# Layer 0's zeros masked earlier, its late queries inside the first batch, output projections beside the maxima, and the quantised weights transposed during the choice

**Profile.** One profiled execution on the slowest core, in us unless ns is written; L12 is line 12 of the kernel. 1 busy time (PEld: TensorE's weight loads), 2 busy tenths in 40 slices (PEclk: granted clock), 3 DMA queues, 4 the chain that ended last, 5 costly groups with the idle time before them and its releaser, 6 DMA issues.

```text
span 650.2 us, 17700 instructions
## 1 busy us (share of the span) xinstructions
PE 574.2 (88%) x7075; PEld 375.2 (58%) x7075; DVE 435.5 (67%) x1201; ACT 300.2 (46%) x520; POOL 210.5 (32%) x329
## 2 busy tenths in 40 slices
PE   8799975799999978798998988898899899899893
PEld 6477732487466643456765564675466476466452
DVE  6688588775455378876747746676776776776771
ACT  3244420111444417425555663555486486475572
POOL 7418440311420030052026735202530530530563
PEclk9999986899999999899999999999899999999997
DMA  6690045003300000000001127002231231231220
GB/s 152 162 326 13 3 133 159 21 14 110 150 2 2 2 1 1 1 1 3 2 2 50 47 65 249 2 2 68 67 93 43 67 93 43 72 89 42 68 52 18
DMA packets 45330, 40.42 MB, mean 62 GB/s; under 512 B 13139, under 2 KB 36727, under 8 KB 45120
## 3 DMA queue, kind: packets, MB, share of 16 engines
q1 hardware_dynamic: 40320, 29.87, 15.1%
q0 software_dynamic: 3584, 8.76, 5.5%
q10 hardware_dynamic: 1344, 0.66, 0.4%
HBM read 30.71 MB, written 8.81 MB: 61 GB/s over the span
## 4 chain that ended last, share of the span: by engine, by line
PE 71%; DVE 15%; issue 5%; ACT 4%; DMA 3%; POOL 1%; ACTq 0%; DVEq 0%; POOLq 0%
PE psum L2083 8%; PE psum L2057 7%; PE psum L669 7%; PE psum L679 6%; PE psum L2067 5%; PE psum L730 5%; PE psum L646 3%; PE psum L588 3%; PE psum L740 2%; PE psum L982 2%; PE psum L1501 2%; DVE scr L1175 2%; PE psum L749 1%; DMA scr<-y_d,rowi 1%; PE psum L685 1%
## 5 line engine op out<-in xcount | busy, mean ns | idle before, releaser
L396 ACT ACTIVATE scr<-psum 128x1024 f32<-128x1024 f32 x64 | 65.5, 1024 | 97.6 <-PE psum L679 36.6
L1618 ACT ACTIVATE b1r<-big 128x512 f32 x160 | 87.9, 620 | 33.8 <-DVE be L1824 27.5
L512 DVE TENSOR_REDUCE Mp<-psum 128x8 f32<-128x1024 f32 x64 | 77.8, 1220 | 20.6 <-PE psum L691 10.0
L669 PE MATMUL psum<-scr 32*128 32x256 f32 x512 | 72.1, 400 | 9.5 <-ACT scr L396 4.0
L368 POOL TENSOR_TENSOR scr<-KT,hmask 128x256 f32<-128x256 f32 x64 | 37.5, 612 | 128.8 <-DVE scr L1420 42.3
L679 PE MATMUL psum<-Qa,scr 32*128 32x128 f32 x1024 | 74.5, 283 | 0.0
L588 PE MATMUL psum<-fill,identb 128*128 128x512 bf16 x242 | 64.0, 405 | 0.0
L679 PEld LDWEIGHTS psum<-Qa,scr 32*128 32x128 f32 x1024 | 62.1, 186 | 1.9 <-issue 1.1
L669 PEld LDWEIGHTS psum<-scr 32*128 32x128 f32 x512 | 45.1, 184 | 28.4 <-issue 16.9
L1977 DVE COPY scr<-psum 128x512 f32<-128x512 f32 x48 | 33.2, 692 | 37.7 <-PE psum L2067 37.5
L2067 PEld LDWEIGHTS psum<-ident,scr 128*128 128x128 f32 x232 | 24.6, 142 | 47.4 <-issue 25.9
(11 more groups left out here) (416 smaller groups left out, 1211.3 us busy)
## 6 DMA issues: line engine op xcount, KB each, us to landing
y_d<-scr SPq DMA_DIRECT2D x36, 130.0 KB
big<-in_L_ffn_W SPq DMA_DIRECT2D x2, 2048.0 KB, 10.1
big<-in_L_ffn_W SPq DMA_DIRECT2D x8, 512.0 KB, 9.3
big<-in_L_ffn_W SPq DMA_DIRECT2D x1, 4096.0 KB, 13.7
b1r<-in_L_ffn_b SPq DMA_DIRECT2D x1, 2048.0 KB, 11.0
scr<-y_d,rowi POOLq DMA_INDIRECT x36, 3.6
b2r<-in_L_ffn_b SPq DMA_DIRECT2D x1, 512.0 KB, 12.8
xn_d<-xn SPq DMA_DIRECT2D x1, 512.0 KB, 3.6
```

Of the source, the lines that this page charges most:

```text
L396: act.activation(PT[i % 2][:, c, :], pair(WU), ACT.Exp, scale=SCALE).then_inc(S(f"exp{c}"), 1)
L512: dve.tensor_reduce(Mpe[:, :, :, :, c, DH], pair(2 * c).rearrange("p (r b j k) -> p r b j k", r=2, b=2, j=2), AX.X, ALU.max, negate=True). ...
L669: ins = pe.matmul(bank[2 * e + r][:, 2 * P * c:2 * P * c + 2 * P], QT[rows, c, i, :], Km[rows, i % KB, c, :, :].rearrange("p v k -> p (v k)"),
L1618: ins = act.activation(W2d[d % len(W2d)][:, F * u:F * u + F], W2[k.layer][:, bass.ds(e * F, F)], ACT.Copy)
```

**Starting point.**

| | us |
|---|---|
| median of 3 runs | 656.22 |
| lowest and highest run | 652.84, 657.77 |
| the profiled execution | 651.94 |
| its span, first to last instruction | 650.2 |
| PE busy in the span | 574.2 |
| DVE busy | 435.5 |
| ACT busy | 300.2 |
| POOL busy | 210.5 |

**Computes.**

```
for L in 0..3:
    q = layernorm(x) @ Wq ; k, v = ctx @ Wk, ctx @ Wv        # 16 heads of 8
    s = q @ k.T / sqrt(8)                                    # per head, 128 x 128
    L0: s = where(s == 0, -1e30, s)
    L1: s = where(mask, s, -1e10)
    x = x + softmax(s) @ v @ Wo (+ bias)
    n = layernorm(x)
    L0: each of 8 experts picks its 128 best tokens by route probability; x += p * gelu-FFN(n)
    L1: 4-bit weights, 16-bit activations, gated FFN         # x += ...
    L2: each token goes to one of 8 experts ; L3: four rounds over 16 experts
```

**Change tried.**

1. Layer 0's beginning: TensorE's `turn(1)` moves behind `phase(1)`; `mask_zeros(0, 0)` and `mask_zeros(0, 1)` now stand ahead of `first_keys(2)` and `first_keys(3)`; `queries(2)` and `queries(3)` move into batch 0, between `mask_weights(0, 0)` and `mask_zeros(1, 1)`, and ScalarE copies them after its first exponential. The wait of `turn_maxima(0)` for the four copied queries moves behind `phase(4)`.
2. Layers 1 to 3: for batches 0 to 4 (`beside_maxima`) the projection goes into columns 256 to 383 of bank 6, beside the turned maxima (columns 0 to 255). `turn_outputs` no longer waits for `x_res`; VectorE does `shifted_queries` ahead of `residual`; `attend` of the next batch waits for `x_res` instead.
3. The choice: the nine transposes of quantised weights leave their place and go, three at a time, behind the matmuls of rounds 0 to 2, each with 2 fillers in place of 4; 6 fillers in place of 8 remain ahead. ScalarE takes over the last five tiles of `normalise_rest` (with a shift that GpSimd computes in two small steps).
4. GpSimd's start: one semaphore for both first weight loads; the first `pool_rstd` ahead of the second weight copy.

```diff
@@ attention, PSUM places and waits
+        def beside_maxima(L, i):
+            return L > 0 and i < B - 3
+
+        def projected(L, i):
+            return bank[6][:, 256:256 + D] if beside_maxima(L, i) else outs(i)[:, P:2 * P]
...
             def residual(i):
-                dve.wait_ge(S("proj_ps"), n0 + i + 1)
+                if beside_maxima(L, i):
+                    dve.wait_ge(S("max_ps"), n0 + i + 4)
+                else:
+                    dve.wait_ge(S("proj_ps"), n0 + i + 1)
...
-                dve.tensor_tensor(xi, xi, outs(i)[:, P:2 * P], ALU.add).then_inc(S("x_res"), 1)
+                dve.tensor_tensor(xi, xi, projected(L, i), ALU.add).then_inc(S("x_res"), 1)
...
+                first_queries = i + 1 < B and beside_maxima(L, i - 2)
+                if first_queries:
+                    shifted_queries(i + 1)
                 if i > 1:
                     residual(i - 2)
-                if i + 1 < B:
+                if i + 1 < B and not first_queries:
                     shifted_queries(i + 1)
...
+                if c == 0 and beside_maxima(L, i - 2) and i > 1:
+                    pe.wait_ge(S("x_res"), n0 + i - 1)
...
-                if 0 < i < B - 1:
+                if 0 < i < B - 1 and not beside_maxima(L, i - 1):
                     pe.wait_ge(S("x_res"), n0 + i)
...
             def out_project(i):
                 pe.wait_ge(S("oT_copied"), n0 + i + 1)
+                if beside_maxima(L, i):
+                    pe.wait_ge(S("oU_copied"), n0 + i + 2)
@@ layer 0's beginning on TensorE
             if L == 0:
-                turn(1)
                 first_values(1)
             phase(0)
...
             if L == 0:
-                queries(2)
-                queries(3)
+                turn(1)
+                pe.wait_ge(S("consts"), 1)
+                mask_zeros(0, 0)
                 first_keys(2)
+                mask_zeros(0, 1)
                 first_keys(3)
-                pe.wait_ge(S("consts"), 1)
-                for c in range(2):
-                    mask_zeros(0, c)
             phase(2)
             if L == 0:
-                pe.wait_ge(S("q_copied"), 4)
+                pe.wait_ge(S("ctx_copied"), 3)
             turn_maxima(0)
...
                 mask_weights(i, 0)
+                if i == 0:
+                    queries(2)
+                    queries(3)
...
                 phase(2 * i + 4)
+                if i == 0:
+                    pe.wait_ge(S("q_copied"), 4)
                 mask_weights(i, 1)
@@ the choice
-            pe.wait_ge(S("late_copied"), 5)
+            pe.wait_ge(S("late_copied"), 2)
+            pe.wait_ge(S("wq4"), 1)
...
-                if r + 1 < len(BITS):
+                if r < 3:
+                    pe_turn_quantised(pe, r)
+                    unread(pe, 0, 2)
+                elif r + 1 < len(BITS):
                     unread(pe, 0, 4)
...
-            normalise_rest(dve, 0)
...
-            unread(pe, 5, 8)
-            pe.wait_ge(S("wq4"), 1)
-            for n in range(3):
-                for t in range(QC):
-                    ins = pe.transpose(bank[[0, 1, 5][n]][:, P * t:P * t + P], wqr[:, n, P * t:P * t + P], ident[:, :])
-                ins.then_inc(S("late_ps"), 1)
+            unread(pe, 5, 6)
+
+        def pe_turn_quantised(pe, n):
+            for t in range(QC):
+                ins = pe.transpose(bank[1 + n][:, P * t:P * t + P], wqr[:, n, P * t:P * t + P], ident[:, :])
+            ins.then_inc(S("late_ps"), 1)
...
+            act.wait_ge(S("shift0_ready"), 1)
+            for b in range(EARLY, B):
+                act.activation(xn[:, b, :], x[:, b, :], ACT.Identity, scale=rstd[:, b:b + 1], bias=m2[:, b:b + 1]
+                               ).then_inc(S("xn_ready"), 1)
@@ GpSimd
-            pool.wait_ge(S("ld_w01"), 16)
+            pool.wait_ge(S("ld_w0"), 32)
             pad(PAD[0:1])
-            pool.wait_ge(S("ld_w00"), 16)
+            pool_rstd(pool, link, XL[0], 0)
             pad(PAD[1:2])
...
+                    pool.wait_ge(S("rstd_ready"), part(XL[0] + 1, 1))
+                    link(pool, pool.tensor_tensor(m2[:, EARLY:B], mv[:, EARLY:B, 0], rstd[:, EARLY:B], ALU.mult))
+                    pool.tensor_scalar(m2[:, EARLY:B], m2[:, EARLY:B], -1.0, None, ALU.mult).then_inc(S("shift0_ready"), 1)
```

More of the change, by code:

```diff
@@ L421, in act_attention @@
                 copy_xnT(1)
-                copy_queries(range(2, 4))
                 act_first_keys(act, 2)
@@ L433, in act_attention @@
                     exp(i, 0)
-                if i == 0 and L > 0:
+                if i == 0:
                     copy_queries(range(2, 4))
@@ L748, in out_project @@
                 pe.wait_ge(S("oT_copied"), n0 + i + 1)
-                pe.matmul(outs(i)[:, P:2 * P], oT[:, :], wo[:, L, :], start=True, stop=True
+                if beside_maxima(L, i):
+                    pe.wait_ge(S("oU_copied"), n0 + i + 2)
+                pe.matmul(projected(L, i), oT[:, :], wo[:, L, :], start=True, stop=True
                           ).then_inc(S("proj_ps"), 1)
@@ L1131, in pe_choice @@
                           ).then_inc(S("digit_ps"), 1)
-                if r + 1 < len(BITS):
+                if r < 3:
+                    pe_turn_quantised(pe, r)
+                    unread(pe, 0, 2)
+                elif r + 1 < len(BITS):
                     unread(pe, 0, 4)
+            pe.wait_ge(S("late_copied"), 5)
             pe.wait_ge(S("pick_step"), 1)
@@ L1325, in act_later_weights @@
             act.activation(rw[:, 1, :], bank[3][:, 2 * E8:3 * E8], ACT.Copy).then_inc(S("late_copied"), 1)
+            act.wait_ge(S("shift0_ready"), 1)
+            for b in range(EARLY, B):
+                act.activation(xn[:, b, :], x[:, b, :], ACT.Identity, scale=rstd[:, b:b + 1], bias=m2[:, b:b + 1]
+                               ).then_inc(S("xn_ready"), 1)
             for n in range(3):
                 act.wait_ge(S("late_ps"), n + 3)
-                act.activation(wqT[:, n, :], bank[[0, 1, 5][n]][:, 0:QF], ACT.Copy).then_inc(S("late_copied"), 1)
+                act.activation(wqT[:, n, :], bank[1 + n][:, 0:QF], ACT.Copy).then_inc(S("late_copied"), 1)
         def scale_of(k):
@@ L2366, in _ @@
             link(pool, pool.memset(wq[:, :, :, :], 0.0))
-            pool.wait_ge(S("ld_w01"), 16)
+            pool.wait_ge(S("ld_w0"), 32)
             pad(PAD[0:1])
-            pool.wait_ge(S("ld_w00"), 16)
+            pool_rstd(pool, link, XL[0], 0)
             pad(PAD[1:2])
             link(pool, pool.memset(hmask[:, :], 1.0))
-            for i in range(2):
-                pool_rstd(pool, link, XL[0], i)
+            pool_rstd(pool, link, XL[0], 1)
             link(pool, pool.affine_select(out=hmask[:, :], in_=hmask[:, :], compare_op=ALU.is_ge, fill=0.0, base=0,
@@ L2459, in _ @@
             for n, k in ((1, "L0_xattn_Wk"), (0, "L0_xattn_Wq")):
-                act.dma_start(wraw[:, n, :], a[k]).then_inc(S(f"ld_w0{n}"), 16)
+                act.dma_start(wraw[:, n, :], a[k]).then_inc(S("ld_w0"), 16)
             act.dma_start(craw[:, 4:8, :], a["ctx_1024"][4:8].rearrange("b p d -> p b d")).then_inc(S("ld_ctx1"), 16)
```

**Estimate beforehand.** The chain that ended last ran 71% over TensorE and 15% over VectorE, so savings count where TensorE waits. Gains of 1.8 + 1.55 + 0.75 = 4.1 take the median 656.22 to 652.1 us; range 647.5 to 657.5.

**After the run.** The kernel now needs 0.99% less time.

The changed kernel took 648.08 us in the median of four runs (646.94 to 650.59), the kernel before on the same chip 655.03 (four runs, 652.84 to 657.77): ratio 0.9901, 95% interval 0.9873 to 0.9929. The profiled execution took 646.94 with a span of 645.2, against 651.94 and 650.2 before: 5.0 less, where 4.1 was forecast. From here on "last logits" is the last product of layer 0's router, "first round" the first counting round of the choice.

What follows compares the result with a forecast made beforehand.

Steps and rivals of the forecast that it cites:

- The sum: Whole kernel: the gains of the three places add to 4.1 us, giving 652.1 from the median 656.22; chance 0.66.
- Part 1: Layer 0's beginning: reordering gives a head start of 2.3 us, partly given back in batch 0; gain 1.8.
- Part 2: Batches 0 to 4 of layers 1 to 3: 0.15 each in layer 1, 0.08 each in layers 2 and 3; gain 1.55.
- Part 3: The choice: moving the quantised transposes and five rows lets the first round start near 88.35, not 89.14; gain 0.75.
- probabilities are ready at 87.62: The choice: probabilities are ready when VectorE starts on the rest of the normalising, at 87.62.
- the 0.5 named for the second half: The choice: the second half of TensorE's transposes of the probabilities takes 0.5, from 1.04 for 8.
- The forecast's own 88.35: The choice: the first counting round can start near 88.35 in place of 89.14.
- delay only its preparations: The choice: GpSimd's two small steps delay only GpSimd's own preparations.
- The transposes under the rounds hide as said: The choice: nine transposes and 2 fillers, as long as the 4 fillers replaced, hide in rounds of 2.0 set by VectorE.
- The clock: Rival: TensorE's low clock level in the choice lasts past the fillers ahead of the experts; 1.5 lost, 653.6; chance 0.07.
- The late load: Rival: layer 2's expert load, 5 us later, makes expert gathers queue; 6.4 more on the path, 658.5; chance 0.06.
- a gather over 4: Sign of being wrong: a gather takes more than 4, where gathers were expected to land in 2.6.

Runs made afterwards that it cites:

- two timed series of the whole: The whole changed kernel against the kernel before, timed twice: 648.08 us, ratio 0.9901, and again 648.97 us, ratio 0.9908.
- queries ahead: Changed kernel with the late queries back ahead of layer 0's second phase, and ScalarE's copies ahead of the first exponential; 648.87 us, ratio 0.9921 to the kernel before.
- choice only: Kernel before with only the choice's changes (transposes under rounds, five rows on ScalarE) and one semaphore for both first weight loads; 650.53 us, ratio 0.9929.
- beginning only: Kernel before with only the changes to layer 0's beginning and GpSimd's start; 651.79 us, ratio 0.9949.
- beside everywhere: Changed kernel with the projection beside the maxima in layer 0 as well; 647.46 us, ratio 0.9886 to the kernel before.
- beside only: Kernel before with only the `beside_maxima` changes in layers 1 to 3; 653.5 us, ratio 0.9971.
- choice only again: Second series of the kernel before with only the choice's changes; 649.98 us, ratio 0.9946.
- five small operations: Changed kernel with five tiny VectorE memsets where the five row operations had stood; 647.95 us, ratio 0.9888 to the kernel before.
- copies behind: Changed kernel with GpSimd's four copies of layer 1's weights moved behind its numbering of the tokens; 649.44 us, ratio 0.9919 to the kernel before.
- numbering late: Kernel before with GpSimd's numbering of the tokens waiting until VectorE has written the probabilities; 655.02 us, ratio 1.0012.

**Why the prediction was right, and where it was not.**

**The sum** was 4.1 and the profiled executions differ by 5.0; the median of the runs, 648.1, lies 4.0 below the 652.1 on record and inside the range. Of these 4.0, 1.2 is the anchor (656.22 was the median of the three runs shown, 655.03 that of the runs beside the changed kernel), and 0.9 the gain in the profile above 4.1. The other 1.9 is scatter between runs or the unsettled excess of the timed gains over the steps. In gains, 4.1 was forecast, the steps show 5.0, and the two timed series of the whole give 6.5 and 6.0. So the mechanisms are told by the steps, while the time at the end holds 1 to 1.5 us that none of them explains; it fell inside the range 0.6 above its lower edge.

**Part 1** held step by step, each within 0.2 (`turn(1)` took 0.64 for 0.45, phase 1 ended 0.1 sooner). Laying the old rows end to end gave 20.15 for the turned maxima (20.18), 28.55 for the odd phase of batch 1 (28.67), and a gain of 1.8 (1.64 there, 1.86 at the last logits; the 0.22 between them is one batch of 7.05 in the trace of before, the fourth to the fifth turned maxima, where the others take 6.82). The run with the queries ahead shows how they split, 0.5 and 1.3.

**Part 2** came out at 1.54 against 1.55, by two errors that cancel. In layer 1 the step took 1.05 from turned maxima to phase, from a batch where TensorE had been waiting for Qa; without that wait it is 0.94. Four batches gained 0.25 each, not five 0.15: 1.0 against 0.75. In layers 2 and 3 the ten batches of 0.08 gave 0.42 and 0.12. Of the five batches meant, only the steps between the fourth and eighth turned maxima became shorter, and in layer 3 the exponential holds them, with 1.28 from its start to the phase as before (412.89 to 414.17).

**Part 3** was too small: 0.75 against 1.24 at the first round and 0.37 behind it. The step that failed is "probabilities are ready at 87.62": it took the 2.13 of the two operations as their length, while 0.84 of it was GpSimd's conversion beside them. Against that, TensorE's part was dearer than the 0.5 named for the second half. The forecast's own 88.35 lies 0.73 behind 87.62, 0.2 more than it gives a reason for. From the probabilities' end to the first round it is 0.75 in choice only and queries ahead, where the clock was high, and 0.99 in the changed kernel, where the eight took 1.49. GpSimd's steps "delay only its preparations", as said, but that delay is what freed VectorE. The transposes under the rounds hide as said, even at the low clock (0.88 and 1.06 in a round of 2.0).

**The rivals.** *The clock:* rounds 1 and 2 ran their transposes and fillers at the low level (three transposes in 0.88 where round 0 took 0.53), yet hidden. The first window is of the changed kernel, the second fence of beginning only, whose rounds hold no transposes:

```profile
90.00:94.00 4.00, 3.51 (x13) 1.46 (x12) 3.63 (x12) 1.80 (x3) 0.00 (x0) 0.50 0.05 11
```

```profile
90.00:92.00 2.00, 1.36 (x5) 0.46 (x5) 1.80 (x7) 0.00 (x0) 0.00 (x0) 0.50 0.92 252
```

The low level comes in both, and beside everywhere ran all three groups of transposes in 0.53 each. The kernel before had 1.00 from 90 to 94. So the low level comes with and without the transposes, and these runs do not show that they brought it. The rule cited in the prediction ("TensorE: Matmul & The Clock Gate", section "Part 4: PE-mode transpose", of the Trainium skill) is neither borne out nor contradicted by them. *The late load* did not reach the gathers. It was issued 3.1 later (92.73 against 89.59; the forecast's 94.5 counts without the 1.86 saved ahead of it, with which it is 94.59), and its last window with traffic ends at 108, before at 106 (us, PE, PEld, DVE, ACT, POOL, PEclk, DMA share, GB/s):

```profile
104.00:106.00 2.00, 0.87 (x16) 0.78 (x16) 0.97 (x7) 0.00 (x0) 0.00 (x0) 0.50 1.14 340
106.00:108.00 2.00, 0.00 (x0) 0.00 (x0) 1.90 (x12) 0.00 (x0) 0.00 (x0) 0.50 0.45 136
```

The first gather was issued at 110.64. One later gather did take more than 4, though (4.02 from issue to landing), and TensorE waited for it (PE):

```profile
122.59 0.33 PE L980 MATMUL psum<-ident,xs 128*128 128x128 f32 x1 [1.40 <-DMA xs<-xn_d,idx]
```

It was issued at 118.52, when the load had long ended, so it is not that rival. By the prediction's own words a gather over 4 is a sign of being wrong. It does not single out the load: single gathers took 3.4 to 3.7 in three more traces (beside only, choice only again, five small operations), each after the load had ended. From the first gather on, the rest of layer 0 gave back 1.1 of the 3.5 gained by then (57.86 before, 58.96 after).

**What to carry to other kernels.**

Where two engines finish together at a join, price each chain by itself and undo each half in a run of its own: here either half was worth nothing up to the join and both together 1.2. Before you take an operation's length from a row, look at what GpSimd was doing beside it, since that may be what you are reading. And for an edit of 1 to 2 us, compare the stage it touches: in the stages around it the clock and the gathers scatter by more.

**What the runs showed of the hardware.**

A GpSimd conversion (128x1024, int32 to f32) and VectorE's f32 operations between SBUF tiles went one at a time: VectorE's pair took 2.13 with it and 1.29 without. In the kernel before, the second of the pair started at 86.17, beside a conversion that ran from 86.03 to 87.15; it ended at 87.70, 0.55 behind it, where without it the second takes 0.68 (DVE):

```profile
86.17 1.52 DVE L1112 TENSOR_TENSOR scr<-lt,r 128x512 f32<-128x512 f32 x1
```

It works the other way round too. The conversion took 1.12 there, 1.21 in the changed kernel and 1.50 in copies behind, and in all three it ended 0.90 after the end of the VectorE operation that ran when it started (86.26 to 87.15, 85.06 to 85.95, 84.45 to 85.35). So whichever started first went through at its own pace, and the other waited. In the changed kernel VectorE's operation was the first, and it lost nothing.

What GpSimd does and what VectorE does both matter. An iota of the same size beside the same pair cost nothing (83.69 to 84.68 beside the pair that began at 83.76 and took 1.29, in the changed kernel). Beside the rows it did: the second row took 1.05 in place of 0.34 to 0.39, as shown under the run with the numbering late.

The Trainium skill, "SBUF — State Buffer", sections "SBUF: two separate sides" and "Who interferes with whom", says that VectorE and GpSimd share one pair of ports as an exclusive lock, taken by a VectorE operation with two inputs in SBUF only against a GpSimd operation that reads SBUF. The pair and the conversion agree with it (0.84 lost), and so does the iota beside the pair, which reads nothing (0 lost). I had not weighed that rule in the prediction, and it would have pointed at this place.

TensorE's clock fell and rose at other places in different executions of the same code (first batch of layer 0 at 1.00 in three traces and at 0.50 for up to 6 us in choice only), which moved single stages by 1 to 3 us.
